# Mask bias by Relu on ScalarE, another order of VectorE's and TensorE's work at the tile's end: a graph attention kernel

## The diff under test

Two constants are added, 2^-90 and 2^126. M, the matrix that the scores are made from, is multiplied by 2^-90 when it is split. The bias becomes Relu(1 - 2^126 adj), on ScalarE, in four buffers instead of two, issued behind the Exp of the step and ahead of its copies; masking subtracts it from the small scores and multiplies by 2^90. At the last step of a tile the remainder of the turned chunk comes behind the masking and the row maximum, no longer ahead of it; row sums and the additions of the product's halves come behind the masking too. TensorE takes the bounced product ahead of the turned one. The ninth buffer of `pm` is dropped.

```diff
--- before.py
+++ after.py
@@ -36,6 +36,8 @@
 HI, LO = 0, 1
 EPS = 1e-5
 BIG = 1e30
+SMALL = 2.0 ** -90
+STEEP = 2.0 ** 126
 
 
 def is_static(v):
@@ -320,7 +322,7 @@
                     copy(WA[:, :, HI, :], wa_raw).then_inc(wa_hi, 1)
                 if start and j == 7:
                     act.wait_ge(m_done, 1)
-                    copy(M[:, :, HI, :], mP).then_inc(m_hi, 1)
+                    nc.scalar.activation(M[:, :, HI, :], mP, ACT.Copy, scale=SMALL).then_inc(m_hi, 1)
 
             def sums(layer, e, f):
 
@@ -463,7 +465,9 @@
                     low(WA[:, :, LO, :], wa_raw, WA[:, :, HI, :]).then_inc(wa_lo, 1)
                 if start and j == 7:
                     dve.wait_ge(m_hi, 1)
-                    low(M[:, :, LO, :], mP, M[:, :, HI, :]).then_inc(m_lo, 1)
+                    nc.vector.scalar_tensor_tensor(out=M[:, :, LO, :], in0=mP, scalar=SMALL,
+                                                   in1=M[:, :, HI, :].bitcast(F32), op0=ALU.mult,
+                                                   op1=ALU.subtract).then_inc(m_lo, 1)
 
             def sums(layer, e, f):
 
@@ -771,8 +775,8 @@
             return ctx.enter_context(nc.semaphore(name))
 
         adj = sb("adj", [P, SLOTS, CH], F32)
-        pm = sb("pm", [P, NC + 1, CH], F32)
-        bias = sb("bias", [P, 2, CH], BF16)
+        pm = sb("pm", [P, NC, CH], F32)
+        bias = sb("bias", [P, 4, CH], BF16)
         turned = sb("turned", [P, 2, CH], F32R)
         flip = sb("flip_parts", [P, 2, 2, CH], F32R)
         flip_raw = sb("flip_raw", [P, 2, CH], F32)
@@ -783,6 +787,7 @@
         rows = sb("rows_att", [P, 2, D], F32)
         stats, mv = sb("stats_att", [P, 2, 6], F32), sb("mv_att", [P, 2, 2], F32)
         veps, rstd = sb("veps_att", [P, 2, 1], F32), sb("rstd_att", [P, 2, 1], F32)
+        one = sb("one", [P, 1], F32)
         scoreP = [ps(f"scoreP{i}") for i in range(4)]
         turnP = ps("turn_att")
         accP = [ps("accP0"), ps("accP1")]
@@ -794,7 +799,7 @@
         z_out = [sem(f"z_out{i}") for i in range(Z)]
         z_back = [sem("z_back0"), sem("z_back1")]
         q_done, q_hi, q_lo = sem("q_done"), sem("q_hi"), sem("q_lo")
-        adj_ready, bias_ready = sem("adj_ready"), sem("bias_ready")
+        one_ready, adj_ready, bias_ready = sem("one_ready"), sem("adj_ready"), sem("bias_ready")
         scores_done, masked, mrow_ready, nmax_ready = (sem(n) for n in
                                                        ("scores_done", "masked", "mrow_ready", "nmax_ready"))
         exp_done, weighted, turn_done = sem("exp_done"), sem("weighted"), sem("turn_att_done")
@@ -809,7 +814,7 @@
 
         def slot(a):
 
-            return NC if a == 2 * NC - 1 else a % NC
+            return a % NC
 
         def walk(eng, step):
 
@@ -1036,6 +1041,8 @@
                     if a % NC == 0:
                         act.wait_ge(nmax_ready, 2 * k + (s - 8) // NC + 1)
                     exponential(a)
+                if live(k, s, -1):
+                    mask_bias(k, s, 1)
                 if of_pe(s, 9) and live(k, s, 9):
                     e = nth_turn(k, s, 9)
                     act.wait_ge(turn_done, e + 1)
@@ -1047,6 +1054,15 @@
                     if not is_static(k) or i >= 2:
                         act.wait_ge(dma_av_done, i - 1)
                     bounced_high(PER_TILE * k + at // 2, at % 2)
+
+            def mask_bias(k, s, ahead):
+
+                t, a = BODY * k + s + ahead, (s + ahead) % BODY
+                if not is_static(k) or t >= 4:
+                    act.wait_ge(masked, t - 3)
+                act.wait_ge(adj_ready, t + 1)
+                nc.scalar.activation(bias[:, a % 4, :], adj[:, a, :], ACT.Relu, bias=one[:, :], scale=-STEEP)\
+                    .then_inc(bias_ready, 1)
 
             def exponential(a):
 
@@ -1093,6 +1109,8 @@
                 for i in range(5, NC):
                     late_high(i)
 
+            act.wait_ge(one_ready, 1)
+            mask_bias(0, 0, 0)
             walk(act, step)
             late()
 
@@ -1108,19 +1126,12 @@
                 at = slice(u * P, (u + 1) * P)
                 low(q[:, :, LO, at], qP[:, :, at], q[:, :, HI, at].bitcast(F32)).then_inc(q_lo, 1)
 
-            def mask_bias(k, s, ahead):
-
-                t, a = BODY * k + s + ahead, (s + ahead) % BODY
-                if not is_static(k) or t >= 2:
-                    dve.wait_ge(masked, t - 1)
-                dve.wait_ge(adj_ready, t + 1)
-                nc.vector.tensor_scalar(bias[:, a % 2, :], adj[:, a, :], 0.0, -BIG, ALU.is_le, ALU.mult)\
-                    .then_inc(bias_ready, 1)
-
-            def turning(k, s):
+            def turned_low(k, s):
                 if of_pe(s, 9) and live(k, s, 9):
                     dve.wait_ge(turned_hi, nth_turn(k, s, 9) + 1)
                     low(turned[:, LO, :], turnP[:, :], turned[:, HI, :].bitcast(F32)).then_inc(turned_lo, 1)
+
+            def turning(k, s):
                 if not of_pe(s, DMA_FLIP) and live(k, s, DMA_FLIP):
                     a = (s - DMA_FLIP) % BODY
                     dve.wait_ge(weighted, BODY * k + s - DMA_FLIP + 1)
@@ -1129,7 +1140,33 @@
                         .then_inc(flipped, 1)
 
             def step(k, s):
+                if s % NC < NC - 1:
+                    turned_low(k, s)
                 turning(k, s)
+                if live(k, s, 0):
+                    t, u, c = BODY * k + s, s // NC, s % NC
+                    dve.wait_ge(scores_done, t + 1)
+                    dve.wait_ge(bias_ready, t + 1)
+                    if not is_static(k) or t >= NC:
+                        if of_pe(s, NC):
+                            dve.wait_ge(turn_done, nth_turn(k, s, NC) + 1)
+                        else:
+                            dve.wait_ge(flipped, nth_bounce(k, s, NC) + 1)
+                    if not is_static(k) or t >= 1:
+                        dve.wait_ge(masked, t)
+                    nc.vector.memset(tick[:, :], 0.0)
+                    nc.vector.tensor_tensor_reduce(out=pm[:, slot(s), :], in0=scoreP[s % 4][:, :], in1=bias[:, s % 4, :],
+                                                   scale=1.0 / SMALL, scalar=-2.0 * BIG, op0=ALU.subtract, op1=ALU.max,
+                                                   accum_out=mx[:, u, c:c + 1]).then_inc(masked, 1)
+                    if c == NC - 1:
+
+                        m = 2 * k + u
+                        dve.wait_ge(masked, t + 1)
+                        nc.vector.reduce_max(mrow[:, u, :], mx[:, u, :], AX.X).then_inc(mrow_ready, 1)
+                        dve.wait_ge(mrow_ready, m + 1)
+                        nc.vector.tensor_scalar_mul(nmax[:, u, :], mrow[:, u, :], -1.0).then_inc(nmax_ready, 1)
+                if s % NC == NC - 1:
+                    turned_low(k, s)
                 if s % NC == 0 and of_tile(k, s, 2):
                     row_sums(2 * k + s // NC - 2, s // NC)
                 if s % NC == 7 and of_tile(k, s, 2):
@@ -1137,31 +1174,6 @@
                     dve.wait_ge(x1_in[r], 16 * k)
                     dve.wait_ge(pe_av_done, len(TURNED) * (n + 1))
                     add_rows(n, r)
-                if live(k, s, 0):
-                    t, u, c = BODY * k + s, s // NC, s % NC
-                    dve.wait_ge(scores_done, t + 1)
-                    dve.wait_ge(bias_ready, t + 1)
-                    back = 2 * NC if c == NC - 1 else NC
-                    if not is_static(k) or t >= back:
-                        if of_pe(s, back):
-                            dve.wait_ge(turn_done, nth_turn(k, s, back) + 1)
-                        else:
-                            dve.wait_ge(flipped, nth_bounce(k, s, back) + 1)
-                    if not is_static(k) or t >= 1:
-                        dve.wait_ge(masked, t)
-                    nc.vector.memset(tick[:, :], 0.0)
-                    nc.vector.tensor_tensor_reduce(out=pm[:, slot(s), :], in0=scoreP[s % 4][:, :], in1=bias[:, s % 2, :],
-                                                   scale=1.0, scalar=-2.0 * BIG, op0=ALU.add, op1=ALU.max,
-                                                   accum_out=mx[:, u, c:c + 1]).then_inc(masked, 1)
-                    if c == NC - 1:
-
-                        m = 2 * k + u
-                        dve.wait_ge(masked, t + 1)
-                        nc.vector.reduce_max(mrow[:, u, :], mx[:, u, :], AX.X).then_inc(mrow_ready, 1)
-                        dve.wait_ge(mrow_ready, m + 1)
-                        nc.vector.tensor_scalar_mul(nmax[:, u, :], mrow[:, u, :], -1.0).then_inc(nmax_ready, 1)
-                if live(k, s, -1):
-                    mask_bias(k, s, 1)
                 if s == 12 and (not is_static(k) or k + 1 < NT // 2):
                     q_low(k + 1, 0)
                 if s == 1 and (not is_static(k) or 1 <= k < NT // 2):
@@ -1248,7 +1260,7 @@
                 moments(NT - 1, 1)
                 scaled(NT - 1, 1)
 
-            mask_bias(0, 0, 0)
```

(9 more changed lines are left out.)

## The program it belongs to

```python
def _gc_layer(x, adj, W):
    return jnp.concatenate([x, adj @ x], axis=1) @ W
h = relu(_gc_layer(x, adj, W1)); h = relu(_gc_layer(h, adj, W2))
x = _layernorm(x + h)
# second layer, S = adj + eye
h = x @ W
scores = h @ U @ h.T
scores = jnp.where(S > 0, scores, -jnp.inf)
att = jax.nn.softmax(scores, axis=-1)
x = _layernorm(x + (S * att) @ h)
```

## Baseline

| | |
|---|---|
| median of 3 runs | 1658.75 us |
| profiled execution: its own time / its span | 1659.66 / 1657.8 us |
| busy over the span: PE, PEld, DVE, ACT, POOL | 98%, 82%, 66%, 44%, 35% |
| busy from 1200 to 1300 us: PE, DVE, ACT, POOL | 98.88, 79.22, 42.09, 72.39 us |
| bias on VectorE (L1117), 256 of them | 189.5 us, mean 740 ns |
| masking on VectorE (L1153), 256 of them | 175.9 us, mean 687 ns |
| the two small operations of the row maximum (L1160, L1162) at 1201 us | 0.16 and 0.15 us |
| VectorE's issues behind the masking at 1222.21 us | the next one 0.61 us later |
| TensorE's two chunk products from 1223.89 us | the next scores begin at 1226.81: 1.46 us each, the first matmul's slow start included |
| granted TensorE clock, mean | 0.999 |

### Its profile

The page is one execution under the profiler, slowest core; times in us unless marked ns, Lnnn a source line. Parts: engine busy times, 40 slices in busy tenths (PEclk is TensorE's granted clock), DMA queues, the critical chain, the costliest instruction groups (busy, mean ns, idle before and its releaser), DMA issues. The chain is left out here.

```text
span 1657.8 us, 28491 instructions
## 1 busy us (share of the span) xinstructions
PE 1624.9 (98%) x8164; PEld 1360.0 (82%) x8164; DVE 1099.7 (66%) x2483; ACT 732.6 (44%) x1439; POOL 586.5 (35%) x510
## 2 busy tenths in 40 slices
PE   8999999999999999999999999999999999999997
PEld 6888888888888888888878888888888888888876
DVE  5555454554566656665576787887887777887775
ACT  5554444454444444444324344344344344344343
POOL 0000000000000000000037677677777777777773
PEclk9999999999999999999999999999999999999999
DMA  7655555555556665666856666656666656666651
GB/s 291 221 198 188 186 191 179 189 202 189 206 188 222 206 212 179 219 219 212 297 205 198 206 197 198 211 191 198 206 196 200 213 190 199 211 191 199 205 183 53
DMA packets 195520, 333.33 MB, mean 201 GB/s; under 512 B 21520, under 2 KB 117264, under 8 KB 194576
## 3 DMA queue, kind: packets, MB, share of 16 engines
q1 hardware_dynamic: 188704, 317.02, 58.0%
q10 hardware_dynamic: 6768, 15.73, 2.5%
HBM read 272.11 MB, written 60.56 MB: 201 GB/s over the span
## 5 line engine op out<-in xcount | busy, mean ns | idle before, releaser
L436 DVE TENSOR_TENSOR adj_parts<-adj_raw,adj_parts 128x512 fp32r<-128x512 f32 x512 | 349.7, 691 | 315.4 <-ACT adj_parts L297 314.7
L297 ACT ACTIVATE adj_parts<-adj_raw 128x512 fp32r<-128x512 f32 x512 | 320.7, 631 | 392.8 <-PE aggP L574 389.5
L968 POOL TENSOR_TENSOR pm<-pm,adj 128x512 f32<-128x512 f32 x252 | 336.7, 1349 | 89.5 <-ACT pm L1054 80.1
L285 POOL TENSOR_TENSOR rstd<-veps,neg_half 128x1 f32<-128x1 f32 x32 | 18.0, 562 | 816.4 <-DVE veps L524 816.4
L973 POOL TENSOR_TENSOR flip_parts<-flip_raw,flip_parts 128x512 fp32r<-128x512 f32 x155 | 206.7, 1333 | 133.0 <-ACT flip_parts L1060 131.3
L1153 DVE CUSTOM_DVE_ANT_0 pm<-scoreP,bias 128x512 f32<-128x512 f32 x256 | 175.9, 687 | 100.3 <-PE scoreP L1261 92.2
L1054 ACT ACTIVATE pm<-pm,nmax 128x512 f32<-128x512 f32 x256 | 182.3, 713 | 110.5 <-DVE nmax L1162 110.5
L1276 PE MATMUL accP<-node_x,flip_parts 128*128 128x512 f32 x620 | 230.6, 406 | 0.0
L572 PE MATMUL aggP<-adj_parts,node_x 128*128 128x512 f32 x512 | 201.4, 393 | 7.7 <-DVE adj_parts L436 7.7
L1259 PE MATMUL scoreP<-node_h,q 128*128 128x512 f32 x512 | 204.5, 399 | 1.7 <-PEq L69 1.7
L572 PE MATMUL aggP<-adj_parts,node_h 128*128 128x512 f32 x512 | 202.2, 395 | 0.0
(11 more groups left out here) (180 smaller groups left out, 2654.3 us busy)
## 6 DMA issues: line engine op xcount, KB each, us to landing
adj_raw<-adjT SPq DMA_DIRECT2D x256, 512.0 KB, 3.4
adj<-adjN SPq DMA_DIRECT2D x128, 512.0 KB, 3.6
zd<-adj SPq DMA_DIRECT2D x155, 256.0 KB, 2.2
flip_raw<-zd SPq DMA_DIRECT2D x620, 64.0 KB, 2.1
x1T<-src_parts ACTq DMA_DIRECT2D x7, 1024.0 KB, 8.6
node_h<-x1T SPq DMA_DIRECT2D x14, 512.0 KB, 6.3
src_raw<-xT SPq DMA_DIRECT2D x8, 512.0 KB, 4.7
h1T<-outT ACTq DMA_DIRECT2D x8, 512.0 KB, 3.3
```

Source lines behind the costliest of these rows:

```text
L297: return nc.scalar.activation(out, value, ACT.Copy)
L436: return nc.vector.tensor_tensor(out, value, high.bitcast(F32), ALU.subtract)
L968: return nc.gpsimd.tensor_tensor(pm[:, slot(a), :], pm[:, slot(a), :], adj[:, a, :], ALU.mult)
```

## Expected

The prediction took TensorE's matmuls, busy 98.8% of a steady 100 us, to set the attention stage's pace. Its sum was 1658.75 - 5.5 (transposes' waits) + 0.8 (waits moving elsewhere) = 1654 us, range 1649.5 to 1659.5.

## Measured

New time over old: 0.9964, so close to no change.

| | before | after |
|---|---|---|
| median, us | 1658.62 (6 runs, 1657.92 to 1658.97) | 1652.36 (6 runs, 1650.91 to 1654.80) |
| ratio | | 0.9964, 95% interval 0.9953 to 0.9975 |
| span of the profiled execution | 1657.8 | 1650.6 |
| busy us from 1200 to 1300: PE, DVE, ACT, POOL | 98.88, 79.22, 42.09, 72.39 | 99.31, 55.89, 63.07, 70.40 |

A forecast was written before the change was run, and what follows sets the result against it.

The forecast's parts named there:

- The transposes would not wait any more: Transposes of a tile's first chunk, behind GpSimd's weighting: no more waits, about 0.37 us each, 15 times, 5.5 us gained.
- The remainder would still be waited for: At a tile's end TensorE, filled by the bounced product until 1224.97, still waits 0.3 us for the remainder, where 0.34 was.
- bias and order together bring the earlier maximum: At a tile's end bias, remainder (0.68) and additions no longer precede chunk 7's masking, so it starts 1.7 us earlier.
- The 0.8 us added for waits that move elsewhere: Attention stage: 0.8 us added to the forecast sum for waits that move to other places.
- The end would gain zero to 1 us: Stage end: product directly after the last remainder may lose 1.4 us, last maximum gains 1.5; counted as zero to 1.
- The strongest case for a slower kernel: Relu waits for GpSimd ahead of ScalarE's copy of turned chunks: 0.3 us later per tile, 31 tiles, +9.3, 1662.5 us.
- The room that the prediction saw: ScalarE in the attention stage: room for 0.6 us more per chunk, estimated from its copies of that size, 0.60 to 0.63.

## Afterwards

### Why the time was as predicted, and the reason only in part

The forecast was 1654.0 us with a range of 1649.5 to 1659.5; measured were 1652.36 us for 1658.62, 6.3 us less.

**The main cause.** Once in every two row tiles (one loop body) TensorE waited for two results of VectorE's and GpSimd's work at a tile's end: 0.34 us for the remainder (the low part) of the turned chunk 6, which it multiplies, and 0.23 to 0.29 us for the weighted first chunk, which it transposes and whose Exp needs the row maximum. Both hang on VectorE, which between the masking of chunk 6 and that of chunk 7 also made one bias, 0.34 us of its time. Taking this bias away is what makes the steady bodies faster. With the bias alone on ScalarE and no reordering the kernel took 1648.41 us (ratio 0.9933 to before), and a loop body 49.46 us for 49.79. With one bias in eight moved, the one at that place, the body was 49.50 us; with the seven others moved and that one left, it was 49.78. So VectorE's load as such, which fell from 79 to 56 us in 100, was not it in the steady stretch. Of the whole change's 6.3 us the bodies gave 6.4 (4.9 of them came with the bias alone), the first steps 1.8, and the end took 1.15 back.

**The transposes would not wait any more: right, and priced too low.** The prediction gave this 5.5 us, 15 waits of 0.37 us with the slow start behind each. All 15 are gone in the changed kernel. A wait cost 0.45 us: before the change the transposes at 1577.02 began 0.62 us behind the last score matmul, where 0.23 is usual, and the matmul behind them began 0.41 us later instead of 0.35.

```profile
1576.40 0.40 PE L1261 MATMUL scoreP<-node_h,q 128*128 128x512 f32 x1
1577.02 0.66 PE L1302 MATMUL turn_att<-ident,pm 128*128 128x128 f32 x4 [0.23 <-POOL pm L968]
1577.43 0.48 PE L1276 MATMUL accP<-node_x,flip_parts 128*128 128x512 f32 x1
```

That is 0.45 of the 0.46 us by which a body got shorter (49.79 to 49.33), 6.4 us in 14 bodies.

**The remainder would still be waited for, 0.3 us for 0.34: right.** It is 0.34 to 0.35 us. The remainder went behind masking and maximum, and the bounced product put ahead of the turned one hides just that. With TensorE's old order and all else of the change the waits for it grew to 1.74 and 0.78 us, and the kernel took 1692.89 us.

**That bias and order together bring the earlier maximum and so the gain: right as to the wait, wrong as to what pays.** The prediction lumped bias, remainder and additions together as what no longer stands ahead of the last masking, and never asked what each part does alone. The last masking did move 1.7 us closer to that of chunk 6 (1.36 us behind it for 3.06), as it said, and the order does end the transposes' waits, even with the bias left on VectorE. But with the two new orders alone and the bias on VectorE the kernel took 1669.58 us, ratio 1.0064, so the orders alone cost 10 us: the remainder then comes 0.68 us late, and the next one, of chunk 0, late too. With the bias on ScalarE the orders still shorten the body, 49.33 us for 49.46, but cost more at the end than that brings in 14 bodies, and the whole change is 4 us slower than its first part. So the step that failed is the credit given to the order: of the 0.46 us a body 0.33 came with the bias alone and 0.13 with the orders.

**The 0.8 us added for waits that move elsewhere had no row behind it.** No such sum was found: outside the 14 bodies the span got 0.8 us shorter in all (the first steps and the time before them by 1.9 us, while the end grew by 1.15). That the forecast came within 1.6 us of the median is in part luck, since the bodies and the first steps gave more than it counted and the end gave less.

**The end would gain zero to 1 us: missed.** The prediction said so beside its sum, without adding it. The end lost 1.15 us. The last remainder is followed at once by its product, with no bounced one ahead. The prediction had that loss at 1.4 us, and it was 1.64 (the pause grew from 1.97 to 3.61 us); the gain of 1.5 us from an earlier last maximum, which it set against it, did not come, since ScalarE does its copy of a bounced chunk ahead of the last Exps, and that copy waits for the same TensorE. The pauses before, after and with the bias alone on ScalarE, and ScalarE's wait in the changed kernel (total us, times, longest):

```profile
1622.59 0.50 PE L1276 MATMUL accP<-node_x,turned 128*128 128x512 f32 x1 [1.97 <-DVE turned L1103]
```

```profile
1615.42 0.50 PE L1288 MATMUL accP<-node_x,turned 128*128 128x512 f32 x1 [3.61 <-DVE turned L1121]
```

```profile
1614.03 0.50 PE L1285 MATMUL accP<-node_x,turned 128*128 128x512 f32 x1 [1.64 <-DVE turned L1121]
```

```profile
ACT flip_parts L1076 <- PE accP L1290: 7.1, 1, 7.1
```

A second loss was in the kernel before as well: behind the long pause the granted clock is 0.50 for 3.4 us. From 1622 to 1628 us before, with the pause ending at 1622.59 (columns: window, length, busy us of PE, PEld, DVE, ACT, POOL, granted clock, DMA share, GB/s):

```profile
1622.00:1624.00 2.00, 1.41 (x7) 1.26 (x8) 1.97 (x6) 0.00 (x0) 1.12 (x1) 0.90 0.00 0
1624.00:1626.00 2.00, 2.00 (x8) 1.71 (x7) 1.82 (x12) 0.00 (x0) 0.00 (x0) 0.50 0.70 227
1626.00:1628.00 2.00, 2.00 (x10) 1.67 (x10) 0.05 (x1) 0.75 (x2) 0.04 (x1) 0.75 0.12 35
```

With the bias alone on ScalarE the same pause is 1.64 us, ends at 1614.03, and the granted clock stays at 1.00:

```profile
1614.00:1616.00 2.00, 1.97 (x11) 1.76 (x12) 1.97 (x5) 0.00 (x0) 0.90 (x1) 1.00 0.28 103
1616.00:1618.00 2.00, 2.00 (x14) 1.74 (x13) 1.31 (x10) 0.89 (x2) 0.18 (x1) 1.00 0.54 156
```

From that pause's end to the next group of transposes it is 7.97 us before and after the change and 6.39 us there, so the lower clock costs 1.6 us. Of the 3.9 us by which the bias alone ends better than the whole change, the pause (3.61 for 1.64) is 2.0 and the clock 1.6.

**Not forecast: the first steps.** Up to the first steady body the changed kernel is 1.8 us faster. Before the change TensorE waited there 0.98 us for the first weighted chunk and 0.58, 0.58 and 0.73 us for remainders; after it has no wait for the weighting, and 0.24, 0.24 and 0.82 us for the remainders. Here it is not the bias of chunk 7 that counts most: with the seven others moved and that one left the first steps took 1.96 us less, with that one moved alone 0.82 less. (Both kernels also have the four bias buffers, which no run separates from the move.) The prediction looked at the steady body alone.

**The strongest case for a slower kernel did not come.** The prediction feared 1662.5 us if ScalarE's Relu, ahead of its copies, waits for GpSimd and makes the copy of the turned chunk 0.3 us late in each tile. The Relu does wait for GpSimd, 25 times from 860 to 1605 us, 35 us in all. But the copies behind it still wait for work, not the other way round: all 90 waits for TensorE's transposes stay, 194 us in all, for 297 before. ScalarE has 63 us of work in 100. The room that the prediction saw, 0.6 us a chunk, was an estimate from copies; the Relu takes 0.71. The Trainium skill, "ScalarE: Activation LUTs", in "Rules for kernel authors", says to use VectorE, not ScalarE, for relu. Going by that alone the bias would have stayed. The trace agrees for the operation by itself, 0.42 us on VectorE while GpSimd waited, where the Relu took 0.71; but VectorE's took 740 ns on average, the Relu 712, and where the operation stood counted for more than its length.

**What is open.** The steady body is explained by the two waits. The medians are not quite: with chunk 7's bias alone moved the profiled span is 1650.2 us, 2.6 more than with all moved, while the medians differ by 5.5 us. The whole change's times spread over 3.9 us, those of before over 1.1 in the same comparison. The longest, 1654.80 us, also has the lowest mean granted clock of the six, 0.996 for 0.998 or 0.999, so falls of the clock may have a part in it; with the bias alone, though, the two runs at 1.000 are the longer ones (1648.87 and 1649.43 us, for 1647.77 and 1647.95 at 0.999). Which stretch makes the longer ones long no trace here shows.

### What to carry to other kernels

When an engine at 99% waits for another at 79%, find the chain between the two waits and price each operation on it by itself: of the 16 biases in a body of 49.8 us the two made ahead of a tile's last masking, 0.34 us each, held the steady gain (and only one of the two lies ahead of a wait of TensorE's), and the 14 others nearly nothing. Two waits in series share one chain: when the first goes, the second one's time is asked for sooner, so a gain is read from the length of the chain (7.05 to 6.73 us with the bias alone moved, and a body 0.33 us shorter), not from the sum of the waits. A reordering that the loop hides behind other work has to be looked at once more at the end of the stage, where that work isn't there: here the end gave back 1.15 us. And a change made of several parts is measured part by part: the bias alone gave 10.8 us, with the orders 6.3 were left.

### What the runs showed of the hardware

**A VectorE operation of one shape took 0.42 to 1.5 us.** Two biases of the kernel before, in its timeline: the first while GpSimd was at work, the second while it waited.

```profile
1219.04 1.08 DVE L1117 TENSOR_SCALAR bias<-adj 128x512 bf16<-128x512 f32 x1
...
1222.82 0.42 DVE L1117 TENSOR_SCALAR bias<-adj 128x512 bf16<-128x512 f32 x1
```

GpSimd's multiplications, from 1100 to 1500 us, were longer beside it as well: 1355 ns with all biases on VectorE, 1359 with seven of eight there, 1302 with one and 1299 with none. The Trainium skill, "SBUF — State Buffer", in "Who interferes with whom", says that VectorE's tensor_scalar, in a mode that uses two ports, and GpSimd lock each other out of a shared pair of ports for a whole instruction. The trace agrees in kind: the bias that ran beside GpSimd took 1.08 us for 0.42. It was not the cause of the steady gain: with seven of eight biases moved GpSimd had 53 of its 56 ns back and the body stayed at 49.78 us.

**The clock fell behind some pauses of about 2 us and not behind others.** Near the end, as shown above, it fell behind pauses of 1.97 and 3.61 us and not behind one of 1.64: a stretch of 3.4 us at a granted clock of 0.50, 1.2 of 2.4 GHz, in which pairs of matmuls started 0.64 us apart for 0.35. So 0.33 us less of waiting went with 1.6 us of clock. The two kernels with split biases agree: with chunk 7's bias moved the pause there was 1.63 us and the granted clock stayed at 1.00, with the seven others moved it was 1.97 us, and the clock fell to 0.50. But the length of a pause doesn't decide alone. All eight kernels have another pause of 1.94 to 1.96 us 4 to 7 us later, ahead of the next transposes, and the clock fell behind none of them; before the change it is this one:

```profile
1630.56 0.63 PE L1330 MATMUL turn_att<-ident,pm 128*128 128x128 f32 x4 [1.94 <-issue]
```

In the kernel with all of the change but TensorE's old order, the clock fell behind one of 13 pauses of 1.74 us and behind two of three of 2.21 us. What decides between the two levels these runs don't show.

**A pause costs more than the profile's idle time says.** Start to start, the product behind a wait of 0.34 us came 0.73 us after the last score matmul, where successive ones start 0.23 us apart, and it started the next one 0.34 us later instead of 0.23. So such a wait cost 0.6 us.

```profile
1223.16 0.40 PE L1261 MATMUL scoreP<-node_h,q 128*128 128x512 f32 x1
1223.89 0.50 PE L1276 MATMUL accP<-node_x,turned 128*128 128x512 f32 x1 [0.34 <-DVE turned L1103]
1224.23 0.28 PE L1278 MATMUL accP<-node_x,turned 128*128 128x256 f32 x1
```
